# Attention's first rounds: logits in another order of PSUM banks, two copies moved from ACT to DVE, and products of the identity ahead of the first tokens

### What does this kernel compute?

```
xn = layernorm(x)                                  # 2 x 2048 x 256
a  = xn + token_attention(layernorm(xn)) * gamma1  # 16 heads of 16 features per sequence, 2048 x 2048 logits each
a  = a + channel_attention(layernorm(a)) * gamma2  # 8 groups of 32 channels, logits of 32 x 32
out = xn + a + ffn(xn)                             # 8 experts, top 1: relu(xn W1[e] + b1[e]) W2[e] + b2[e], gated

# token attention: q is also the key
logits = (2 q.q' - |q|^2 - |q'|^2) / sqrt(16) * tau;  softmax over keys;  times v;  times Wo
```

### What was edited?

1. `LOGITS = (2, 4, 0)`: the logits of q use banks 2 and 3, then 4 and 5, then 0 and 1. PE no longer waits for all of stage one before the first of them: q = 0 and 1 wait for all of `q_taken` and for the last group's first two tiles of v, q = 2 also for the turned z and for `w_taken`. The other tiles of v are waited for before q = 3.
2. In cycle 0, PE does the values of q = 0 and 1 between the logits of q = 4 and 5.
3. `one_old` holds before cycle 44 too. That is so in one cycle, c = 21, where q = 63 is the last of head 1.
4. DVE copies what `wvc_turned` and `b1_turn` made, in cycles 14 and 16, in place of ACT.
5. ACT loads the first head's scale into its register before the last `take_w`, not after.
6. `keep_awake`: 16 products of the identity with itself (128 columns, into bank 6), before PE's first transposes, as soon as `pool_step` is 2.

```diff
@@ -542,7 +542,7 @@
             nc.vector.tensor_tensor(lg, lg, rb.unsqueeze(1).broadcast_to([P, TILES, NE]), ALU.add
                                     ).then_inc(lg_ready, 1)
 
-        def act_before_attention(act):
+        def act_before_attention(act, head_scale):
             def make_xn(G, par):
 
                 act.wait_ge(neg_mean_ready, G + 1)
@@ -594,6 +594,9 @@
                     take_turned(G + 1, 1 - par, 1)
                 for t in range(GT):
                     take_v(G, t)
+                if last:
+                    act.wait_ge(scales_made, 1)
+                    act.reg_load(head_scale, tau_bits[0:1, 0:1])
                 take_w(G, par)
 
             act.wait_ge(weights_loaded, 16 * N_WEIGHTS)
@@ -623,6 +626,12 @@
             group(GROUPS - 1, 1, last=True)
 
         def pe_before_attention(pe):
+            def keep_awake():
+
+                pe.wait_ge(pool_step, 2)
+                for _ in range(16):
+                    nc.tensor.matmul(ps[:, AV, 0:P], ident[:, :], ident[:, :], start=True, stop=True)
+
             def turn(G, par, k):
 
                 if k == 0:
@@ -694,6 +703,7 @@
                     product_v(G, par, t)
                 product_w(G)
 
+            keep_awake()
             pe.wait_ge(consts_made, 1)
             for k in range(KC):
                 turn(0, 0, k)
@@ -728,6 +738,7 @@
         QUADS = 4
         QUAD = P // QUADS
         AV, EX = 6, 7
+        LOGITS = (2, 4, 0)
 
         tile_loaded = [sem(f"tile_loaded{k}") for k in range(3)]
         logits_ready = sem("logits_ready")
@@ -935,25 +946,17 @@
 
             @block.scalar
             def _(act):
-                act_before_attention(act)
                 head_scale = act.alloc_register("head_scale")
-
-                act.wait_ge(scales_made, 1)
+                act_before_attention(act, head_scale)
                 for q in range(HALVES):
                     if q == DEEP - 2:
                         act.wait_ge(lg_ready, 1)
                     if q == 1:
                         act.wait_ge(logits_shifted, 1)
                         nc.scalar.activation(ex, lg, ACT.Exp).then_inc(logits_exp, 1)
-                    if q == 45:
-                        act.wait_ge(b1_turned, 1)
-                        nc.scalar.copy(wvcT[:, :, :], ps[:, EX].rearrange("p (a b) -> p a b", a=KC)).then_inc(b1_copied, 1)
-                    if q == 51:
-                        act.wait_ge(b1_turned, 2)
-                        nc.scalar.copy(b1T, ps[:, EX, 0:NE * FC]).then_inc(b1_copied, 1)
-                    if q % PER_HEAD == 0:
+                    if q % PER_HEAD == 0 and q > 0:
                         act.reg_load(head_scale, tau_bits[0:1, q // PER_HEAD:q // PER_HEAD + 1])
-                    at = 2 * (q % BUFFERS)
+                    at = LOGITS[q % BUFFERS]
                     act.wait_ge(logits_ready, q + 1)
                     at_least(act, av_done, q - DEEP + 1)
                     nc.scalar.activation(probs[:, q % DEEP], ps[:, at:at + 2].rearrange("p a b -> p (a b)"),
@@ -1061,6 +1064,13 @@
                 taken = takings(plan)
                 head, phases = 0, 0
                 for c, (ys, hs) in enumerate(plan):
+                    if c == 14:
+                        dve.wait_ge(b1_turned, 1)
+                        nc.vector.tensor_copy(wvcT[:, :, :], ps[:, EX].rearrange("p (a b) -> p a b", a=KC)
+                                              ).then_inc(b1_copied, 1)
+                    if c == 16:
+                        dve.wait_ge(b1_turned, 2)
+                        nc.vector.tensor_copy(b1T, ps[:, EX, 0:NE * FC]).then_inc(b1_copied, 1)
                     if c == START - 1:
                         turn_x(0)
                     ends = head < HEADS - 1 and c == cycle_of_head(head + 1)
@@ -1169,20 +1179,25 @@
 
                 plan = expert_plan()
                 taken = takings(plan)
-                pe.wait_ge(tr_taken, KC * GROUPS)
                 pe.wait_ge(q_taken, KC * GROUPS)
+                pe.wait_ge(v_taken, GT * (GROUPS - 1) + 2)
+                for q in range(BUFFERS):
+                    if q == BUFFERS - 1:
+                        pe.wait_ge(tr_taken, KC * GROUPS)
+                        pe.wait_ge(w_taken, GROUPS)
+                    logits(q)
                 pe.wait_ge(v_taken, GT * GROUPS)
-                pe.wait_ge(w_taken, GROUPS)
-                for q in range(BUFFERS):
-                    logits(q)
                 pe.wait_ge(o_cleared, 1)
                 for c, (ys, hs) in enumerate(plan):
                     halves = range(BUFFERS * c, min(BUFFERS * (c + 1), HALVES))
-                    one_old = c >= START and (halves[0] + 1) % PER_HEAD == 0 and halves[0] + 1 in halves
+                    one_old = (halves[0] + 1) % PER_HEAD == 0 and halves[0] + 1 in halves
                     if one_old:
                         values(halves[0])
                     for q in range(BUFFERS * (c + 1), min(BUFFERS * (c + 2), HALVES)):
                         logits(q)
+                        if c == 0 and q == BUFFERS + 1:
+                            values(0)
+                            values(1)
                     if c == 2:
                         ranks()
                     if c == 14:
@@ -1191,7 +1206,9 @@
                         b1_turn()
                     new_head = [q for q in halves if q % PER_HEAD == 0 and q > halves[0]]
                     cut = new_head[0] if new_head else halves[0]
-                    if not one_old:
+                    if c == 0:
+                        cut = 2
+                    if c > 0 and not one_old:
                         for q in range(halves[0], cut):
                             values(q)
                     experts(ys, hs, taken[c])
```

### What does the profiler show before the change?

The page is one execution under the profiler, slowest core; times in us unless marked ns, Lnnn a source line. Parts: engine busy times, 40 slices in busy tenths (PEclk is TensorE's granted clock), DMA queues, the critical chain, the costliest instruction groups (busy, mean ns, idle before and its releaser), DMA issues. The chain is left out here.

```text
span 1303.9 us, 42432 instructions
## 1 busy us (share of the span) xinstructions
PE 1263.5 (97%) x18291; PEld 722.2 (55%) x18291; DVE 458.5 (35%) x1227; ACT 1043.3 (80%) x1182; POOL 216.0 (17%) x310
## 2 busy tenths in 40 slices
PE   6989899999999999999999999999999999999988
PEld 4543334555555555555555555555555555556877
DVE  5974010222223223222322222222322322324967
ACT  5779999888888888888888888888888888884120
POOL 3211443101001111111111110101111111102860
PEclk9999999999999999999999999999999999999999
DMA  6688445865374465565555545547457557433663
GB/s 186 204 259 217 91 102 152 191 171 130 103 188 122 127 173 139 126 158 150 126 139 165 135 120 170 129 119 188 110 128 189 121 128 188 126 139 121 148 130 128
DMA packets 161459, 193.44 MB, mean 148 GB/s; under 512 B 64152, under 2 KB 128664, under 8 KB 157816
## 3 DMA queue, kind: packets, MB, share of 16 engines
q1 hardware_dynamic: 148008, 168.83, 49.1%
q0 software_dynamic: 13264, 21.90, 7.0%
HBM read 154.63 MB, written 35.95 MB: 146 GB/s over the span
## 5 line engine op out<-in xcount | busy, mean ns | idle before, releaser
L959 ACT ACTIVATE shared<-ps 128x1024 f32<-128x1024 f32 x1024 | 969.4, 1040 | 126.7 <-PE ps L1096 126.4
L1119 PE MATMUL ps<-shared,work 128*17 128x256 f32 x7680 | 479.2, 381 | 1.0 <-issue 1.0
L1096 PE MATMUL ps<-mov,stat 52*128 52x512 f32 x2048 | 345.7, 433 | 11.8 <-ACT shared L959 9.5
L982 DVE TENSOR_TENSOR work<-ps,work 128x256 f32<-128x256 f32 x258 | 109.6, 425 | 566.2 <-PE ps L1141 563.9
L1119 PEld LDWEIGHTS ps<-shared,work 128*17 128x17 f32 x7680 | 220.1, 98 | 153.3 <-issue 28.6
L1096 PEld LDWEIGHTS ps<-mov,stat 52*128 52x128 f32 x2048 | 167.2, 185 | 197.3 <-issue 107.9
L1132 PE MATMUL ps<-XNW,work 128*32 128x256 f32 x2496 | 196.0, 390 | 0.0
L1141 PE MATMUL ps<-work,XNW 128*32 128x128 f32 x4992 | 191.1, 273 | 0.5 <-issue 0.5
L1141 PEld LDWEIGHTS ps<-work,XNW 128*32 128x32 f32 x4992 | 148.7, 110 | 51.9 <-issue 1.0
L799 POOL DMA_DIRECT2D y_slots<-work x39 | 22.1, 567 | 554.4 <-DVE work L988 506.8
L1132 PEld LDWEIGHTS ps<-XNW,work 128*32 128x32 f32 x2496 | 51.7, 108 | 106.5 <-issue 100.0
(11 more groups left out here) (166 smaller groups left out, 631.8 us busy)
## 6 DMA issues: line engine op xcount, KB each, us to landing
XNW<-in_L_ffn_W_dram SPq DMA_DIRECT2D x78, 1024.0 KB, 6.2
stat<-q_parts SPq DMA_DIRECT2D x192, 128.0 KB
mov<-q_parts SPq DMA_DIRECT2D x192, 64.0 KB
q_parts<-XNW SPq DMA_DIRECT2D x16, 512.0 KB, 4.7
x_slots<-work SPq DMA_DIRECT2D x1, 4992.0 KB, 17.6
early<-x_slots SPq DMA_DIRECT2D x156, 32.0 KB, 2.3
early<-in_L_ffn_b_dram SPq DMA_DIRECT2D x39, 128.0 KB, 8.1
y_slots<-work POOLq DMA_DIRECT2D x39, 128.0 KB, 2.0
```

What stands on the lines that cost most here:

```text
L959: nc.scalar.activation(probs[:, q % DEEP], ps[:, at:at + 2].rearrange("p a b -> p (a b)"), ACT.Exp, scale=head_scale).then_inc(probs_ready, 1)
L982: ins = nc.vector.tensor_tensor(ysb[:, slot], ps[:, EX, 0:D], ysb[:, slot], ALU.add)
L1096: last = nc.tensor.matmul(ps[:, at + r], stat[rows, head % 2, m * P:(m + 1) * P], mov[rows, head % 2, half * 512:(half + 1) * 512], start= ...
L1119: last = nc.tensor.matmul(ps[32 * j:32 * j + VW, AV, half * 256:(half + 1) * 256], Vh[:, head % 2, m], probs[:, q % DEEP, j * 256:(j + 1) ...
```

### How long did it take before?

| What | Value |
|---|---|
| runs, us | 1301.29, 1301.33, 1304.65; median 1301.33 |
| profiled execution, span | 1303.9 us |
| PE busy | 1263.5 us (97%) |
| ACT busy | 1043.3 us (80%) |
| DVE busy | 458.5 us (35%) |
| POOL busy | 216.0 us (17%) |
| mean granted clock of PE | 0.995 |
| exponentials (L959) | 1024, 969.4 us |
| logits (L1096) | 2048, 345.7 us; idle before them 11.8 us |
| values (L1119) | 7680 rows, 479.2 us |

### What was predicted before the run?

ACT's exponentials were taken to set the pace before cycle 44 and PE after it. The terms 2.8 + 0.4 + 1.3 + 0.8 + 0.7 = 6.0 us, off 1301.33, gave 1295.3 us, range 1292.3 to 1299.2.

### Did it help?

New time over old: 0.9939, so faster.

The changed kernel takes **1294.10 us** (median of 4 runs, 1294.08 to 1297.68), beside 1302.76 for the kernel before (4 runs, 1301.29 to 1304.65): a ratio of 0.9939 with a 95% interval of 0.9925 to 0.9953 (worked out from the single runs, so not the quotient of the two medians). It is 0.6% faster, a small gain but clear of the noise. The profiled execution after has a span of 1292.4 us, that before 1303.9.

A forecast was written before the change was run, and what follows sets the result against it.

The forecast's parts named there:

- Start: Stage one: products before the first transposes raise PE's clock early, so `bq` and later groups come 2.8 us earlier.
- clock falls back before the q products: Rival, stage one: the clock drops again after the products, leaving 0.9 of 2.8 us; 1297.2 us, chance 0.17.
- the start is absorbed: Rival, late stage one: DVE's wait for a store, held by DMA queues, swallows the 2.8 us; 1298.1 us, chance 0.10.
- Entry: Start of attention: the pair of values fills PE's wait before the logits of q = 5, saving 0.4 us.
- what was gained ahead of it is idle time: Entry: starting q = 0 earlier gains nothing, since ACT's router exponential still waits for DVE and begins at 94.05.
- the entry's drop goes too: Rival, entry: the clock does not fall, so ACT's 1.63 us go instead of 0.4; 1294.1 us, chance 0.10.
- Copies: Before q = 45 and 51: with DVE copying, ACT's waits and copies go, saving 1.3 and 0.8 us.
- the second drop stays: Rival, cycle 15: ACT's pause at q = 42 recurs, the clock falls again, 1.3 us are lost; 1296.6 us, chance 0.18.
- Cycle 21: Head 1's end: with q = 63 first, its turn runs under three logits, saving 0.7 us after deducting 0.2.
- the step from the sum to the time: Whole kernel: the 6.0 us sum, taken from the runs' median 1301.33, gives 1295.3 us.

The follow-up runs named there:

- e2: The kernel before plus only the 16 products of the identity (`keep_awake` and its call); 1299.06 us.
- e6: The changed kernel with 28 transposes of the identity in place of the 16 products; 1295.97 us.
- e10: The changed kernel with 42 transposes of the identity in place of the 16 products; 1297.01 us.
- e7: The changed kernel with 48 products of the identity in place of 16; 1302.37 us.
- e4: The changed kernel with the entry as before: old order of banks, waits, pair of values and register load; 1296.4 us.
- e3: The changed kernel with the two early copies back on ACT, before q = 45 and 51; 1299.09 us.
- e0: The changed kernel run again unaltered, as yardstick beside later experiments; 1294.48 us.
- e1: The changed kernel without the 16 products of the identity; 1300.01 us.
- e5: The changed kernel with `one_old` holding only from the experts' cycles on, so cycle 21 is as before; 1295.8 us.
- e8a: The changed kernel with only the router's exponential moved, before q = 2 in place of q = 1; 1293.41 us.
- e8: The changed kernel with the router's exponential before q = 2, not q = 1, and the ranks in cycle 5, not 2; 1296.34 us.
- e9: e8a plus 6 products of the identity while PE waits for the first exponentials and 8 before the last stage's first Gram matrix; 1294.95 us.

### Why was the prediction right?

Forecast 1295.3 us in 1292.3 to 1299.2; measured 1294.10 and 1294.48. Term by term:

- *Start, 2.8 forecast:* 2.79 us at `bq`, 2.73 at q = 1 with the squares alone (e2). The rows took 6.51 us and ended at 9.79, 0.8 us before my estimate. The clock rose, and the pause of 0.62 us did not lose it. The rival "clock falls back before the q products" is what happened in e6, whose transposes ended 2 us before z. The Trainium skill ("TensorE: Matmul & The Clock Gate", "Part 4: PE-mode transpose"), which spoke for that rival, says that transposes don't count as activity of PE in the way products do. The traces differ: 0.213 to 0.109 us per transpose within e6, 3.67 us for the q products in e10. So it was not their kind that kept the eight early transposes of before from raising the clock; what did, no run isolates. That the start is absorbed is refuted by e2 and e7: 2.7 and 5.8 us arrive at q = 1. SP's store shifted along (DVE waits 5.11 us for it, as the earlier trace rows with 5.16).
- *Entry, 0.4 forecast:* 0.1 to 0.3 by equal clock, from e4 and the table, and not clear of nothing. What the pair of values was to save, ACT's wait for q = 6, is still there when the clock falls: 1.68 us over q = 5 and 6 in e3 and e10 (new order), 1.74 at q = 6 in e2 (old order), all with 6.8 us of low clock. The step "what was gained ahead of it is idle time" holds (1.07 us shrink to 0.26 or nothing). The profile of after shows 2.03 less from 1 to 12, the rival "the entry's drop goes too", but e0, e1, e3, e5, e6, e7 and e10 have the same entry and the drop.
- *Copies, 1.3 + 0.8 forecast:* 2.25 together (e3), as 1.39 and 0.86. The first is 1.78 at q = 45, a little beyond my upper bound of 1.7, less the 0.39 at q = 48 that I had not foreseen. I had tied it to the clock in cycle 15: ACT lost the same there at half clock (1.77 in before) as at full (1.77 in e2, 1.78 in e3), so the drop was not what made the copy dear. Whether it would have eaten the gain, as the rival "the second drop stays" says, is not shown: it came back in none of the thirteen later profiles. The values behind the four transposes took 1.49 us in after. DVE's copy took 0.69 us where I allowed 0.59, hidden as forecast.
- *Cycle 21, 0.7 forecast:* 0.76 (e5), 0.78 (before against after). The 0.24 us that ACT still waits at q = 66 are the 0.2 that I deducted.

With the middle of the entry these come to 2.7 + 0.2 + 2.25 + 0.77 = 5.9 us; 6.0 was forecast. **What failed is the step from the sum to the time.** I took 6.0 from 1301.33, the median of the three runs shown; the kernel before, timed 18, 16 and 11 times beside the experiments, stands at 1303.2 to 1303.3, so the base was 2 us too low. And the medians differ by 8.7 us in both sets, 2.7 more than the sum. These two errors nearly cancel, and without that luck the forecast would have been 1297.3.

The other 2.7 us are not settled. The profiled pair differs by 11.47 us, of which the parts explain 5.9. The rest is mostly what this one execution of before had and after had not: the low clock at the entry (about 1.8), ACT's pause at q = 42 (1.29), and two pauses of PE at 295 and 372 us, which make most of the 1.97 from 132 to last. For the medians the record has three candidates, and no experiment parts them:

- *The start.* Where the clock rises as late as in e1, the squares are worth 4.1 us at q = 1 (96.55 - 92.45) and not 2.7. How often the kernel before rises that late its single profile doesn't say.
- *PE's pauses in the long stage.* From q = 180 to 220 and from 260 to 290 the exponentials take 44.23 and 34.20 us in before, 43.81 and 33.61 in e1, and 43.31 and 32.59 in after; of the other kernels only e8a loses more than 0.4 us in one of the two. So the only two kernels with nothing ahead of the first transposes lose 2.5 and 1.5 us there, with these rows (before twice, then e1). That would also fit e2, whose median gains 4.3 us by the squares alone. It is one profile of each.

```profile
295.21 0.31 PE L1141 MATMUL ps<-work,XNW 128*32 128x128 f32 x3 [0.54 <-issue]
372.68 0.61 PE L1119 MATMUL ps<-shared,work 128*17 128x256 f32 x3 [1.00 <-issue]
368.43 0.61 PE L1122 MATMUL ps<-shared,work 128*17 128x256 f32 x3 [0.41 <-issue]
```

- *The clock.* The mean granted clock is on record for every run: 0.9962 over the 45 runs of before beside the experiments, 0.9976 over the nine of the changed kernel (its first four and e0), that is 9.9 and 6.3 us at half clock. At the prices measured below (1.8 us for 6.8, 1.7 for 3.4) the difference is worth an estimated 1.0 to 1.8 us. Why before has more of it is not shown; the squares alone don't change it (0.9959 over the eight runs of e2).

### What carries over to other kernels?

If PE has nothing to do while the first tile loads, let it multiply something harmless until just before the tile is there: 16 products bought 2.7 to 4.1 us here, and such work ending 2 us too early (e6) or 6 us too late (e7) lost all of the 2.7. Weigh small edits by stretches between marks in the traces, which here mostly repeat to 0.02 us, and not by medians of runs that scatter by 3 us; and take the base of a forecast from more than three runs when they span 3 us. Moving a wait that an engine's long chain hangs on (the ranks, e8) moves everything behind it on that engine too: follow that to its next deadline before trying it.

### What did the hardware show beside that?

- **The same pause may or may not cost the clock.** In after, PE waits before the first Gram matrix, and the clock is low for 3.4 us afterwards; in e8a the same wait is followed by full clock. Timeline of after, its windows, and the row of e8a:

```profile
1195.43 0.70 PE L1546 MATMUL ps<-late 128*128 128x256 f32 x2 [2.22 <-DVE late L1423]
```

```profile
1197.00:1198.00 1.00, 1.00 (x5) 0.82 (x5) 1.00 (x4) 0.00 (x0) 0.69 (x2) 0.50 0.85 273
```

```profile
1196.28 0.70 PE L1546 MATMUL ps<-late 128*128 128x256 f32 x2 [2.23 <-DVE late L1423]
```

  The last stage takes 111.4 us in the three profiles without a fall at that wait or some 50 us later, 112.9 to 113.1 in those that have one (but 114.3 in e5), 114.7 to 114.8 in those with two: about 1.7 us each. At the entry a low clock of 6.8 us costs 1.8 us (12.69 - 10.93).
- **PE pauses inside runs of products**, released by "issue" in the profile, up to 1.41 us (e8a at 361 us). Before has two, of 0.54 and 1.00 us; e1 and e8a have one near the second of these (q = 270), e3 and e9 one of 0.84 and 0.81 us near 1055 us, the other kernels none over 0.4 us in the long stage. The cause is not shown, but the traces point at one: each of these six pauses ends 2.9 to 3.4 us after a 16 KB transfer of the DMA queue that the profile calls "instruction" (q8) began, and those begin 7.8 to 8.0 us apart in the mean. So PE may have been waiting for its next instructions.
- **ACT's pause at q = 42** (1.18 us of idle time in the earlier trace rows, 1.29 by the ends of its exponentials) was in before's profile alone, of fourteen.
